# Normalisation on two engines: ScalarE multiplies by the factor in the last two graph layers, VectorE takes four more second masks in each

### Which function is being tuned?

```python
def attention_layer(x, adj, W, a, slope):          # layers 0, 2 (slope 0.2) and 3 (slope 0.01)
    Wh = x @ W
    e = (Wh @ a[:64])[:, None] + (Wh @ a[64:])[None, :]
    e = leaky_relu(e, slope)
    p = softmax(where(adj > 0, e, -9e15), axis=1)
    return elu(p @ Wh)

def series_layer(h, adj, w_k, w_q):                # layer 1
    h = h - h.mean(-1); h = h / norm(h)
    s = softmax((h @ w_k) @ (h @ w_q).T / sqrt(8))
    a = adj * s; a = a / a.sum(-1)
    return (a + a @ a / 2 + (a @ a) @ (a @ a) / 6) @ h

x = layernorm(x + attention_layer(x, adj, L0...))
x = layernorm(x + series_layer(x, adj, L1...))
x = layernorm(x + attention_layer(x, adj, L2..., 0.2))
x = layernorm(x + attention_layer(x, adj, L3..., 0.01))
```

### Which lines change?

The normalisations are numbered 0 to 3 after their layers. The multiplication by the reciprocal deviation moves from VectorE to ScalarE for the four groups of number 2 and the first three of number 3: four activations of 64 columns each with a scale per partition, in place of one instruction over 256. A semaphore of its own counts them. Of the second masks, units 9, 11, 13 and 15 of both layers move from GpSimd to VectorE. The lists of all four engines are ordered anew in these layers; TensorE computes the same products.

```diff
+        x_act_ready = sem("x_act_ready")
...
+        def norm_by_act(i):
+            return norm_at(2, 0) <= i < norm_at(3, NG - 1)
+
+        def norms(i):
+            return sum(norm_by_act(m) == norm_by_act(i) for m in range(i + 1))
+
+        def wait_x(engine, i):
+            engine.wait_ge(x_act_ready if norm_by_act(i) else x_ready, norms(i))
+
...
-        SECOND_BY_DVE = [tuple(range(8)), tuple(range(8)), tuple(range(8))]
+        SECOND_BY_DVE = [tuple(range(8)), (0, 1, 2, 3, 4, 5, 6, 7, 9, 11, 13, 15), (0, 1, 2, 3, 4, 5, 6, 7, 9, 11, 13, 15)]
...
-                sp.wait_ge(x_ready, norm_at(3, g, half) + 1)
+                wait_x(sp, norm_at(3, g, half))
...
             i, b, qs = norm_at(layer, g, half), norm_at(layer, g) % 2, within(half)
             pool.wait_ge(mv_ready, i + 1)
+            if norm_by_act(norm_at(layer, g) - 2):
+                pool.wait_ge(x_act_ready, norms(norm_at(layer, g) - 2))
             pool.tensor_scalar(v[:, b, 0, qs], mv[:, b, qs, 1], LN_EPS, None, ALU.add).then_inc(v_ready, 1)
             pool.wait_ge(v_ready, i + 1)
...
             last_piece(pool, 1, 1)
             norm_pool(pool, 1, 3)
-            masks_pool(pool, 1, 8, 12)
+            masks_pool(pool, 1, 8, 9)
+            masks_pool(pool, 1, 10, 11)
+            masks_pool(pool, 1, 12, 13)
             norm_pool(pool, 2, 0)
-            masks_pool(pool, 1, 12, 16)
+            masks_pool(pool, 1, 14, 15)
             norm_pool(pool, 2, 1)
             last_piece(pool, 2, 0)
+            last_piece(pool, 2, 1)
             norm_pool(pool, 2, 2)
-            last_piece(pool, 2, 1)
             norm_pool(pool, 2, 3)
-            masks_pool(pool, 2, 8, 12)
+            masks_pool(pool, 2, 8, 9)
+            masks_pool(pool, 2, 10, 11)
+            masks_pool(pool, 2, 12, 13)
+            masks_pool(pool, 2, 14, 15)
             norm_pool(pool, 3, 0)
-            masks_pool(pool, 2, 12, 16)
...
+        def normalize_act(act, layer, g):
+
+            i, b = norm_at(layer, g), norm_at(layer, g) % 2
+            act.wait_ge(centered_ready, i + 1)
+            act.wait_ge(rstd_ready, i + 1)
+            for q in range(GT):
+                last = act.activation(x[:, g * GT + q, :], y[:, g * GT + q, :], ACT.Copy, scale=rstd[:, b, 0, q:q + 1])
+            last.then_inc(x_act_ready, 1)
+
...
-            signs_act(act, 1, 0, 2)
+            signs_act(act, 1, 0, 3)
             turned_act(act, turn_at(1, 2), 2)
-            signs_act(act, 1, 2, 4)
+            signs_act(act, 1, 3, 5)
             scales_act(act, 1, 2)
             spread_act(act, 1, 2)
-            signs_act(act, 1, 4, 5)
+            signs_act(act, 1, 5, 6)
             turned_act(act, turn_at(1, 3), 3)
-            signs_act(act, 1, 5, 6)
             scales_act(act, 1, 3)
             signs_act(act, 1, 6, 7)
             spread_act(act, 1, 3)
             signs_act(act, 1, 7, 12)
             exp_act(act, 1, 0)
-            signs_act(act, 1, 12, 16)
+            signs_act(act, 1, 12, 15)
+            normalize_act(act, 2, 0)
+            signs_act(act, 1, 15, 16)
             exp_act(act, 1, 1)
             turned_act(act, turn_at(2, 0), 0)
             scales_act(act, 2, 0)
             spread_act(act, 2, 0)
+            normalize_act(act, 2, 1)
             turned_act(act, turn_at(2, 1), 1)
-            exp_act(act, 1, 2)
             scales_act(act, 2, 1)
             spread_act(act, 2, 1)
-            signs_act(act, 2, 0, 4)
+            exp_act(act, 1, 2)
+            signs_act(act, 2, 0, 2)
+            normalize_act(act, 2, 2)
+            signs_act(act, 2, 2, 3)
             turned_act(act, turn_at(2, 2), 2)
+            signs_act(act, 2, 3, 4)
             exp_act(act, 1, 3)
             scales_act(act, 2, 2)
-            signs_act(act, 2, 4, 5)
+            signs_act(act, 2, 4, 6)
+            normalize_act(act, 2, 3)
             spread_act(act, 2, 2)
-            signs_act(act, 2, 5, 6)
             turned_act(act, turn_at(2, 3), 3)
             scales_act(act, 2, 3)
             signs_act(act, 2, 6, 7)
             spread_act(act, 2, 3)
-            signs_act(act, 2, 7, 12)
+            signs_act(act, 2, 7, 14)
             exp_act(act, 2, 0)
-            signs_act(act, 2, 12, 16)
+            signs_act(act, 2, 14, 16)
             exp_act(act, 2, 1)
+            normalize_act(act, 3, 0)
+            normalize_act(act, 3, 1)
             exp_act(act, 2, 2)
+            normalize_act(act, 3, 2)
             exp_act(act, 2, 3, 0)
...
+                if al == NL - 1:
+                    wait_x(dve, norm_at(al, g))
...
             masks_dve(dve, 1, 8, 9)
             pair_dve(dve, 1, 0)
             pair_dve(dve, 1, 1)
+            pair_dve(dve, 1, 2)
+            rows_dve(dve, 1, 0)
             masks_dve(dve, 1, 9, 10)
-            rows_dve(dve, 1, 0)
-            masks_dve(dve, 1, 10, 11)
             residual_dve(dve, 1, 0, 0)
-            pair_dve(dve, 1, 2)
-            masks_dve(dve, 1, 11, 12)
+            second_dve(dve, 1, 9, 10)
+            masks_dve(dve, 1, 10, 12)
             residual_dve(dve, 1, 0, 1)
+            masks_dve(dve, 1, 12, 13)
+            second_dve(dve, 1, 11, 12)
             statistics_dve(dve, 2, 0)
+            pair_dve(dve, 1, 3)
             layer_norm_dve(dve, 2, 0, 2)
-            masks_dve(dve, 1, 12, 13)
-            pair_dve(dve, 1, 3)
-            layer_norm_dve(dve, 2, 0, 3)
             rows_dve(dve, 1, 1)
             masks_dve(dve, 1, 13, 14)
             residual_dve(dve, 1, 1, 0)
+            second_dve(dve, 1, 13, 14)
             masks_dve(dve, 1, 14, 16)
             residual_dve(dve, 1, 1, 1)
             sd_dve(dve, 2, 0)
...
             pair_dve(dve, 2, 0)
             pair_dve(dve, 2, 1)
             pair_dve(dve, 2, 2)
+            rows_dve(dve, 2, 0)
             masks_dve(dve, 2, 9, 10)
-            rows_dve(dve, 2, 0)
-            masks_dve(dve, 2, 10, 11)
             residual_dve(dve, 2, 0, 0)
-            masks_dve(dve, 2, 11, 12)
+            second_dve(dve, 2, 9, 10)
+            masks_dve(dve, 2, 10, 12)
+            second_dve(dve, 2, 11, 12)
+            masks_dve(dve, 2, 12, 14)
             residual_dve(dve, 2, 0, 1)
+            second_dve(dve, 2, 13, 14)
+            pair_dve(dve, 2, 3)
+            masks_dve(dve, 2, 14, 15)
             statistics_dve(dve, 3, 0)
-            masks_dve(dve, 2, 12, 13)
+            rows_dve(dve, 2, 1)
+            masks_dve(dve, 2, 15, 16)
+            residual_dve(dve, 2, 1, 0)
+            second_dve(dve, 2, 15, 16)
             layer_norm_dve(dve, 3, 0, 2)
-            pair_dve(dve, 2, 3)
-            layer_norm_dve(dve, 3, 0, 3)
-            masks_dve(dve, 2, 13, 14)
-            rows_dve(dve, 2, 1)
-            masks_dve(dve, 2, 14, 15)
-            residual_dve(dve, 2, 1, 0)
-            masks_dve(dve, 2, 15, 16)
             residual_dve(dve, 2, 1, 1)
             statistics_dve(dve, 3, 1)
             layer_norm_dve(dve, 3, 1, 2)
-            layer_norm_dve(dve, 3, 1, 3)
             pair_dve(dve, 2, 4)
             pair_dve(dve, 2, 5)
             rows_dve(dve, 2, 2)
             residual_dve(dve, 2, 2, 0)
             residual_dve(dve, 2, 2, 1)
             statistics_dve(dve, 3, 2)
+            pair_dve(dve, 2, 6)
             layer_norm_dve(dve, 3, 2, 2)
-            pair_dve(dve, 2, 6)
             rows_dve(dve, 2, 3, 0)
...
-            turn_pe(pe, turn_at(al, g), x, g, x_ready, norm_at(al, g) + 1)
+            i = norm_at(al, g)
+            turn_pe(pe, turn_at(al, g), x, g, x_act_ready if norm_by_act(i) else x_ready, norms(i))
...
             product_pe(pe, 3, 0, 0, 4)
-            product_pe(pe, 3, 1, 0, 3)
+            product_pe(pe, 3, 1, 0, 4)
             turn_rows_pe(pe, 1, 0)
-            product_pe(pe, 3, 1, 3, 4)
+            product_pe(pe, 3, 2, 0, 1)
             wh_pe(pe, 1, 0)
-            product_pe(pe, 3, 2, 0, 1)
+            product_pe(pe, 3, 2, 1, 2)
             spread_pe(pe, 1, 0)
-            product_pe(pe, 3, 2, 1, 4)
+            product_pe(pe, 3, 2, 2, 3)
...
+            for jp in range(0, 7):
+                unit_pe(pe, 1, (3,), jp)
+            for jp in range(0, 2):
+                unit_pe(pe, 1, (5,), jp)
+            unit_pe(pe, 1, (4,), 0)
+            unit_pe(pe, 1, (5,), 2)
```

More of the change, by code:

```diff
@@ L1139, in layers_dve @@
             product_sums_dve(dve, 3, 1)
+            product_rows_dve(dve, 3, 1)
+            statistics_dve(dve, 1, 1)
             sd_dve(dve, 1, 0)
-            product_rows_dve(dve, 3, 1)
+            layer_norm_dve(dve, 1, 1, 2)
             values_in_pieces(dve, 1, 0, 0)
-            statistics_dve(dve, 1, 1)
+            layer_norm_dve(dve, 1, 1, 3)
             values_in_pieces(dve, 1, 0, 1)
-            layer_norm_dve(dve, 1, 1, 2)
-            layer_norm_dve(dve, 1, 1, 3)
             product_sums_dve(dve, 3, 2)
+            sd_dve(dve, 1, 1)
             product_rows_dve(dve, 3, 2)
+            values_in_pieces(dve, 1, 1, 0)
             statistics_dve(dve, 1, 2)
```

(193 more changed lines are left out.)

### Where does the old version spend its time?

One profiled execution on the slowest core, in us unless ns is written; L12 is line 12 of the kernel. 1 busy time (PEld: TensorE's weight loads), 2 busy tenths in 40 slices (PEclk: granted clock), 3 DMA queues, 4 the chain that ended last, 5 costly groups with the idle time before them and its releaser, 6 DMA issues.

```text
span 365.0 us, 9759 instructions
## 1 busy us (share of the span) xinstructions
PE 340.9 (93%) x4062; PEld 297.9 (82%) x4062; DVE 281.5 (77%) x662; ACT 223.1 (61%) x262; POOL 100.9 (28%) x124
## 2 busy tenths in 40 slices
PE   8399999999988999999999999999999899999891
PEld 5289999844446677689999999999899899899891
DVE  2988989898888899995534322466989998979986
ACT  4999899399998899870000000017999546899300
POOL 8435492641332000000000000122116640116622
PEclk9869999999999999999999999999999999999996
DMA  8999910000000000000000000000000000000000
GB/s 144 106 149 106 107 16 2 3 1 2 0 3 0 2 3 2 0 2 4 2 3 4 2 2 2 4 2 2 0 2 3 2 3 0 2 3 2 16 16 29
DMA packets 5835, 6.81 MB, mean 19 GB/s; under 512 B 416, under 2 KB 5280, under 8 KB 5792
## 3 DMA queue, kind: packets, MB, share of 16 engines
q0 software_dynamic: 4352, 4.20, 12.4%
q1 hardware_dynamic: 1296, 1.73, 1.4%
q10 hardware_dynamic: 144, 0.26, 0.2%
HBM read 18.24 MB, written 0.52 MB: 51 GB/s over the span
## 4 chain that ended last, share of the span: by engine, by line
PE 58%; DVE 18%; ACT 11%; issue 7%; POOL 6%; POOLq 0%; ACTq 0%; DVEq 0%
PE psum L1842 23%; PE psum L1614 16%; PE psum L1818 8%; ACT prob L555 5%; ACT prob L644 4%; PE psum L1851 3%; PE psum L1850 3%; DVE prob L1079 3%; POOL prob L441 3%; DVE prob L1097 2%; DVE prob L947 2%; DVE prob L1110 2%; POOL rstd L409 1%; PE psum L1488 1%; PE psum L1531 1%
## 5 line engine op out<-in xcount | busy, mean ns | idle before, releaser
L1614 PE MATMUL psum<-prob 128*128 128x195 bf16 x1536 | 143.3, 252 | 9.1 <-DVE prob L450 5.9
L1614 PEld LDWEIGHTS psum<-prob 128*128 128x128 fp8e4 x1536 | 136.3, 97 | 12.6 <-issue 6.3
L555 ACT ACTIVATE prob<-r_row,sd 128x1024 int8<-128x1024 f32 x96 | 101.5, 1137 | 0.2
L1842 PE MATMUL psum<-val,prob 128*128 128x128 f16 x1536 | 87.4, 219 | 0.0
L1842 PEld LDWEIGHTS psum<-val,prob 128*128 128x128 f16 x1536 | 86.6, 97 | 0.1
L507 ACT ACTIVATE xT<-psum 128x256 f32<-128x256 f32 x12 | 4.5, 378 | 83.3 <-PE psum L1517 83.3
L407 POOL TENSOR_SCALAR v<-mv 128x4 f32<-128x4 f32 (+1 forms) x13 | 5.6, 432 | 164.7 <-DVE mv L857 164.7
L1850 PE MATMUL psum<-adj,hide 128*128 128x512 fp8e4 x128 | 48.6, 380 | 1.5 <-ACT xT L656 0.6
L1851 PE MATMUL psum<-r_row 72*128 72x512 bf16 (+1 forms) x128 | 48.6, 380 | 0.0
L441 POOL TENSOR_TENSOR prob<-adj,prob 128x512 int32<-128x512 int32 x24 | 33.1, 1384 | 45.8 <-DVE prob L1079 45.8
L1079 DVE TENSOR_TENSOR prob<-prob,adj 128x512 int32<-128x512 int32 x48 | 37.9, 794 | 7.2 <-ACT prob L555 6.5
(11 more groups left out here) (123 smaller groups left out, 379.8 us busy)
## 6 DMA issues: line engine op xcount, KB each, us to landing
adj<-adj_t POOLq DMA_DIRECT2D x16, 256.0 KB, 22.0
x<-x_rows SPq DMA_DIRECT2D x1, 512.0 KB, 7.1
out_rows<-x SPq DMA_DIRECT2D x3, 128.0 KB, 1.8
wts<-weights SPq DMA_DIRECT2D x1, 278.0 KB, 4.5
xT<-x_turned ACTq DMA_DIRECT2D x1, 256.0 KB, 3.2
xT<-x_turned SPq DMA_DIRECT2D x1, 256.0 KB, 3.4
wts<-weights SPq DMA_DIRECT2D x1, 131.0 KB, 3.1
out_rows<-x SPq DMA_DIRECT2D x2, 64.0 KB, 1.7
```

The lines of the kernel that those rows point to most:

```text
L555: act.activation(signs[:, gs, jt, :], r_row[:, gs, :], ACT.Sign, bias=sd[:, al, jt, 1:2]).then_inc(signs_ready, 1)
L1614: last = pe.matmul(pair_sums(n)[:, t, m, :], mask[m][:, g, jt, i * PART:(i + 1) * PART], upper[al][:, jt, m].rearrange("p k f -> p (k f)") ...
L1842: last = pe.matmul(product_sums(k, q), prob16[:, g, jt, a, q * PART:(q + 1) * PART], val16[:, (n + 1) % 2, jt, 0:HALF], start=(q == 0 and ...
```

### How long did it take before?

| | before |
|---|---|
| median of 3 runs | 367.82 us (366.62 to 368.14) |
| profiled execution, its own time | 366.85 us |
| its span in the profile | 365.0 us |
| TensorE matmuls busy | 340.9 us (93%) |
| VectorE busy | 281.5 us (77%) |
| ScalarE busy | 223.1 us (61%) |
| GpSimd busy | 100.9 us (28%) |
| mean granted TensorE clock | 0.978 of full speed |

### What did the forecast say?

TensorE was taken to bound the last two layers, with 4.9 us of waits: 2.3 us won less 0.8 us given back by ScalarE leaves 1.5 us, so 366.3 us, range 363.8 to 369.0.

### Did it help?

Change in run time: -1.0%.

The kernel after takes 363.78 us in the median (363.1 to 364.4, 5 runs) against 367.16 us for the kernel before (5 runs, the three of the table above among them). The medians differ by 3.4 us; the ratio is given as 0.9896, 95% interval 0.9877 to 0.9914, which would be 3.8 us. The profiled execution took 363.13 us, its span is 361.3 us, 3.7 us less than before.

The account below looks back on a forecast made before the run.

Parts of the forecast that it names:

- a fall of TensorE's busy time: Last two graph layers: no matmul is added or removed, so the change could win only from TensorE's waits.
- TensorE bounds these layers, and only its waits can be won: Last two graph layers: TensorE bounds the kernel, and gain can come only from its 4.9 us of waits, not all.
- 2.3 us of the 4.9 us of waits go: TensorE's waits, last 137 us: the 1.0 us for GpSimd's masks and about a third of the other 3.9 us go.
- ScalarE's added work gives back 0.8 us: Last two layers: ScalarE's later signs, after taking seven multiplications, cost 0.8 us of the 2.3 us won.
- nearer 7: ScalarE's seven multiplications: 1.6 us at most for a group, 11 us in all, likeliest nearer 7 us.
- Three of the seven groups, not two: ScalarE's runs of signs, where it is full: two of the seven multiplied groups were said to fall there.
- VectorE ends about 1 us fuller: VectorE, last two layers: eight second masks add 5.5 us, seven multiplications leave, 4.5 us at most.
- shared less with GpSimd: VectorE, last two layers: moving eight second masks off GpSimd leaves VectorE shared less with it; no size given.
- The other side, 370 us, through late turned rows of ScalarE: Layer 2: ScalarE's added work, up to 1.6 us a group, delays signs and turned rows; slower by over 0.5%: 0.16.

### Why was the prediction right in its direction and wrong in its size?

The main cause: four second masks of each layer went from GpSimd to VectorE, and the engines' lists were written anew to fit. Together they keep TensorE fed in the last layer: its last 320 matmuls ran in 28.34 us without a break, after 30.89 us with four. With the eight masks back on GpSimd, and the rest as after, the kernel took 365.97 us, 0.9962 of before where the kernel after has 0.9896, so the masks carry about 2.5 us on these lists. What remains without them is 1.4 us, which belongs to the lists and the normalisation together. With the masks moved alone, each behind its first mask in the old list, the kernel took 370.26 us against 367.35, slower. Neither part is the cause by itself.

The forecast of 366.3 us was 2.5 us above the measured 363.78 us. Of this 0.7 us is its starting point: it began at 367.82 us, the median of three runs, where five runs gave 367.16 us. The rest is the gain, 1.5 us in the sum and 3.4 us measured. Two terms of the sum failed: a fall of TensorE's busy time, which it put at nothing, and 0.8 us given back by ScalarE, which did not show.

- **TensorE bounds these layers, and only its waits can be won.** The first half is right: TensorE ended 3.62 us earlier, with the same 7.5 us behind it. The second half is not: with the same matmuls its busy time fell too, as the next point says.
- **2.3 us of the 4.9 us of waits go: the whole 1.0 us for GpSimd's masks and a third of the rest.** Right as far as it goes: the waits that the profile lists came to 2.5 us after, 2.4 us less; GpSimd's are gone, and those for a pair's reduction fell from 2.2 to 0.9 us. It was the wrong measure of the gain. TensorE's busy time fell as well, by 1.3 us (340.9 to 339.6). The last 320 matmuls are shown as 29.03 us busy in five pieces before and 28.33 us in one piece after. The profile gives each of them about 250 ns, though they follow each other 88 ns apart, and this overlap is lost at each break. So a break cost nearly 0.2 us more than its listed idle time, (29.03 - 28.33) / 4, and the sum left that out. This accounts for 0.7 of the 1.3 us; the other 0.6 us lies ahead of these 320 matmuls and was not traced to breaks. 2.4 and 1.3 us make the 3.7 us of the change in span.
- **ScalarE's added work gives back 0.8 us.** It did not show in the time. With the multiplication put back on VectorE the kernel took 363.38 us, ratio 0.9894 against 0.9896, each known to about 0.7 us. In the profiles ScalarE's product does delay TensorE's end, by 0.4 us (353.82 against 353.39), and shortens the tail behind it by 0.5 us (7.48 against 8.0), since VectorE has one product less there. The work itself was sized rightly, 7.5 us against "nearer 7" forecast. Three of the seven groups, not two, stand among the signs, and still TensorE's listed waits before the turns of the rows are 0.6 us, where they were 0.9 us before.
- **VectorE ends about 1 us fuller.** Wrong: it is 4.5 us less busy. The masks added 6.4 us (11.0 to 17.4) and the products left 5.2 us (8.3 to 3.1), near the forecast; but its first masks fell from 26.0 to 22.4 us and the join of a pair's two parts from 6.5 to 3.6 us, with the same work. The run with only the masks back on GpSimd shows that this is GpSimd's doing: VectorE's own second masks fell by 6.5 us there, but its first masks rose to 27.1 us and it was 1.0 us busier in all (278.0 against 277.0). So on these lists moving the masks cost VectorE nothing; in the old lists it made VectorE 1.0 us busier (282.5 against 281.5). The join stayed at 3.6 us in that run: which of VectorE's instructions are lengthened depends on the lists. The prediction said that VectorE is "shared less with GpSimd", and gave it no size.
- **The other side, 370 us, through late turned rows of ScalarE.** It did not come in the kernel after, and it is a real danger: with the normalisation moved to ScalarE in the old lists the kernel took 370.2 us, as TensorE stood 1.69 us before a turn whose rows ScalarE had put behind two signs.

The groups of VectorE on which this rests: first masks and join before, the join after, and the first masks with only the second masks back on GpSimd.

```profile
L1079 DVE TENSOR_TENSOR prob<-prob,adj 128x512 int32<-128x512 int32 x32 | 26.0, 814 | 6.8 <-ACT prob L555 6.5
L1110 DVE TENSOR_TENSOR prob<-prob 128x260 f32<-128x260 f32 (+1 forms) x9 | 6.5, 721 | 0.3
...
L1143 DVE TENSOR_TENSOR prob<-prob 128x260 f32<-128x260 f32 (+1 forms) x9 | 3.6, 400 | 0.3
...
L1108 DVE TENSOR_TENSOR prob<-prob,adj 128x512 int32<-128x512 int32 x32 | 27.1, 854 | 5.4 <-ACT prob L567 5.1
```

The blocking is seen in the timeline of the kernel before, GpSimd and VectorE, and the same join later with GpSimd idle:

```profile
328.93 1.41 POOL L441 TENSOR_TENSOR prob<-adj,prob 128x512 int32<-128x512 int32 x1 [1.97 <-DVE prob L1079]
329.22 1.40 DVE L1110 TENSOR_TENSOR prob<-prob 128x260 f32<-128x260 f32 x1
...
349.68 0.43 DVE L1107 SCALAR_TENSOR_TENSOR prob<-c,prob 128x260 f32<-128x260 f32 x1
350.14 0.43 DVE L1110 TENSOR_TENSOR prob<-prob 128x260 f32<-128x260 f32 x1
```

The join starts at 329.22 inside a GpSimd mask that runs to 330.34, and ends 0.28 us after it: 1.40 us instead of 0.43. The Trainium skill's page "SBUF — State Buffer", section "Who interferes with whom", says that a VectorE instruction with two SBUF inputs contends with a GpSimd instruction that reads SBUF, and that the pair of ports they share is an exclusive lock; the trace agrees, 1.40 against 0.43 us. The same section says that on trn2 a reduction never contends, and the trace agrees too: three reductions from PSUM, the first two of which overlap a GpSimd mask at 325.69, took 2.72 us together, 0.91 us each, no longer than elsewhere.

What stays open: how the 1.4 us that remain without the masks divide between the lists and the normalisation, where the other 0.6 us of TensorE's busy time went, and how much each place in the lists is worth. Only whole lists of TensorE were exchanged; VectorE's list was never exchanged by itself. The masks were put back into lists that were written for them on VectorE, so the 2.5 us are their worth there; whether new lists fitted to eight masks of each layer on GpSimd could gain as much was not tried.

### What carries over to other kernels?

When work moves between engines that each run a fixed list, measure the move inside the lists that were written for it and also undo it there; tried alone in the old lists, both halves of this change looked like losses of 2.9 us in the median, though in the new lists one is worth about 2.5 us and the other nothing that could be measured. TensorE's old list put into the kernel after cost 15 us, and its new list put into the kernel with only the masks moved cost 3.4 us, so an order belongs to all engines at once. In a sum of an engine's waits, count the breaks as well as their idle time, and price a move off GpSimd by the VectorE instructions that it lengthens.

### What did the hardware show that was not expected?

A VectorE instruction of 0.43 us with two SBUF inputs took 1.40 us when it began during a GpSimd mask of 1.41 us. It goes the other way as well: GpSimd's masks took 1.26 us beside VectorE's reductions from PSUM, and up to 1.73 us in the kernel after, where one began inside a first mask of VectorE. The Trainium skill's "GPSIMD Engine Reference", section "4.1 Engine selection", puts GpSimd at about twice VectorE's time for operations with two inputs; this case agrees, 1385 ns against 688 ns for the same mask.

A short idle spell can cost TensorE its clock. In the kernel with only the normalisation moved, TensorE's busy time in 5 us stretches, with the granted clock behind it, reads:

```profile
310.00:315.00 5.00, 4.97 (x56) 1.00 0.01 3
315.00:320.00 5.00, 2.79 (x27) 0.96 0.00 0
320.00:325.00 5.00, 5.00 (x40) 0.69 0.00 0
325.00:330.00 5.00, 5.00 (x59) 1.00 0.02 3
```

It was busy 2.79 of 5 us, the clock went from the level of 2.4 GHz to that of 1.2 GHz for part of the next stretch (mean 0.69), and only 40 matmuls fitted there where 59 fit in the stretch behind it. From this turn of the rows to the first of the last 320 matmuls TensorE took 12.47 us, and 10.95 us for the same instructions in the kernel before, so the clock cost about 1.5 us on top of the 1.69 us wait. In the kernel before the same place has 4.32 of 5 us busy, and the clock stayed at 1.00.
